# Graph network kernel: constants, edge sort, node table and scatter merged into one block, and two last columns left out of each gather

## What was changed

The blocks for constants, for the sort by `dst`, for the weights and for the scatter become one block, `place_edges`. VectorE first counts the bins alone: 25 compare-and-multiply passes that add up their own result (`accum_out`), with neither scan nor predicated copy. The ranks follow from the counts, and the place of each edge in its bin is now found cut by cut beside the scatter (`locate`), in one first cut of 8 columns and then cuts of 16, with scans over bins and columns and a running base per bin. The node table is made in turns 52 to 77 of the scatter, two bins a turn. The ranks' lists for `dst` are made behind cut 6, the weights behind cut 4. The sort by `src` keeps its scans (`scan_src`), with its positions in cuts of 32. In all seven passes the last two columns, which hold no edge, are no longer gathered.

```diff
+CUT = tuple(range(0, TC, MAXCUT)) + (TC,)
 NCUTS = len(CUT) - 1
-EARLY = 4
+DCUT = 16
+DCUTS = (0, 8) + tuple(range(8 + DCUT, TC, DCUT)) + (TC,)
+NDCUTS = len(DCUTS) - 1
+SORT = (4, 5, 5, 6)
+TABLES, LISTED, ONE = 5, 304, 460
+VALUE, HOT = 112, 6
+NODES = 7
+RANKED_AT, SRC_AT, NODES_FROM = 12, 64, 52
+RANKED_BEHIND = 6
+SHELF = 4
+WEIGHTS_BEHIND = 4
...
+def count_dst(c, s, dve):
+
+
+    st = Steps(dve, c.dve)
+    dve.wait_ge(s.key_loaded["dst"].sem, s.key_loaded["dst"].n + 32)
+    halves_of_key(c, s, dve, "dst")
+    masks = (s.mask, s.run)
+    for b in range(NB // 2):
+        if b >= 2:
+            st.wait(but=1)
+        st(dve.scalar_tensor_tensor(in_halves(masks[b % 2]), in_halves(s.pair), float(b), s.value, ALU.is_equal, ALU.mult,
+                                    accum_out=s.nch[:, b:b + 1]))
+    st.wait()
+    two_counts(c, s, dve)
+    bins_known(c, s, dve)
+    fields_of_key(c, s, dve, "dst")
+    dve.wait_ge(s.key_loaded["src"].sem, s.key_loaded["src"].n + 32)
+    fields(c, s, dve, "src", "dst", s.ends[:, :, 0], s.ends[:, :, 1])
+    dve.wait_ge(c.dve.sem, c.dve.n)
+    dve.sem_inc(s.ends_ready.sem, 1)
+
+
...
+
...
     st = Steps(dve, c.dve)
-    st(dve.tensor_scalar(s.ki[:, :], key[:, :], 7, None, ALU.arith_shift_right))
-    st(dve.tensor_scalar(s.kl[:, :], key[:, :], P - 1, None, ALU.bitwise_and)).wait()
-    st(dve.tensor_copy(binf[:, :], s.ki[:, :]))
-    st(dve.tensor_copy(lof, s.kl[:, :])).wait()
...
+def locate(c, s, dve, cut):
+
...
+    t, n = DCUTS[cut], DCUTS[cut + 1] - DCUTS[cut]
...
+    bins, base, wide = sort_rows(c, SORT)
+    halves = lambda ap: ap.rearrange("p (a e) -> p a e", a=2)
+    hot = c.ps[:, HOT:HOT + 2, 0:NB // 2 * n]
+    area = lambda i: s.tab[:, i * DCUT * NB:i * DCUT * NB + n * NB]
+    run_, one_, two_ = area(0), area(1), area(2)
+    run = run_.rearrange("p (b t) -> p b t", t=n)
...
+    past, step, place = small(8)[:, 0:n], small(9)[:, 0:n], small(10)[:, 0:n]
+    st(dve.tensor_tensor(as_bins(hot), in_banks(s.binf[:, t:t + n].unsqueeze(1).broadcast_to([P, NB, n])),
+                         in_banks(columns(bins)), ALU.is_equal)).wait()
+    for a in range(2):
+        st(dve.tensor_tensor_scan(halves(run_)[:, a, :], halves(s.reset[n])[:, a, :], hot[:, a, :], 0.0, ALU.mult, ALU.add))
+    st(dve.tensor_tensor(as_bins(halves(two_)), as_bins(hot), in_banks(columns(s.dst_both)), ALU.mult)).wait(but=1)
+    st(dve.tensor_tensor(run, run, columns(base), ALU.add)).wait(but=1)
+    st(dve.tensor_reduce(both, by_column(two_), AX.X, ALU.add)).wait(but=1)
+    st(dve.tensor_tensor(halves(one_), halves(run_), hot, ALU.mult)).wait(but=1)
+    st(dve.tensor_copy(both_i, both)).wait(but=1)
+    st(dve.tensor_reduce(low, by_column(one_), AX.X, ALU.add)).wait(but=1)
+    st(dve.tensor_scalar(parts_i[:, 0, :], both_i, SPLIT_BITS, None, ALU.arith_shift_right))
+    st(dve.tensor_scalar(parts_i[:, 1, :], both_i, int(SPLIT) - 1, None, ALU.bitwise_and)).wait()
+    st(dve.tensor_scalar(past, low, -1.0, None, ALU.add))
+    st(dve.tensor_copy(parts, parts_i)).wait()
+    st(dve.scalar_tensor_tensor(step, parts[:, 0, :], float(P), parts[:, 1, :], ALU.mult, ALU.subtract))
+    st(dve.tensor_tensor(place, past, parts[:, 1, :], ALU.add)).wait(but=1)
+    st(dve.scalar_tensor_tensor(step, past, 0.0, step, ALU.is_lt, ALU.mult)).wait()
+    dve.tensor_tensor(s.pos_i[:, t:t + n], place, step, ALU.add).then_inc(s.located.sem, 1)
+    st(dve.tensor_copy(base, run[:, :, n - 1])).wait()
+
+
 def sort_rows(c, banks):
 
 
     return (c.ps[:, banks[1], 128 + i * NB:128 + (i + 1) * NB] for i in range(3))
 
...
-    spare = c.rows[:, :, :, :].rearrange("p h j w -> p (h j w)")[:, 0:2 * G8 * PW].rearrange(
-        "p (h j w) -> p h j w", h=2, j=G8)
+    spare = s.spare.rearrange("p (h j w) -> p h j w", h=2, j=G8)
     slot = lambda q: c.pay[:, q % RING, :, :] if q % RING < 2 else spare[:, q % RING - 2, :, :]
     hid = s.prod[0:64, :, :].rearrange("p j a -> p (j a)")[:, 0:2048].rearrange("p (h b n) -> p h b n", h=2, b=2)
     width = lambda q, b: min(512, size(q) * P - 512 * b)
+    shelf = lambda g: s.ex2[0][:, 2 * G8 * P + g % 2 * SHELF * D:2 * G8 * P + (g % 2 + 1) * SHELF * D].rearrange(
+        "p (n w) -> p n w", w=D)
+    shelves = -(-NB // SHELF)
+    nodes_at = lambda q: [k for k in (2 * (q - NODES_FROM), 2 * (q - NODES_FROM) + 1) if 0 <= k <= NB]
+    stored_at = lambda g: NODES_FROM + (min(NB, (g + 1) * SHELF) + 1) // 2 + 4
+    node_turned, node_made = c.ps[:, NODES, 0:P], c.ps[:, NODES, P:P + D]
 
     with nc.Block() as block:
...
+            sp.wait_ge(s.tails.sem, 6)
+            for dst, src in s.first_weights:
+                sp.dma_start(dst, src).then_inc(s.x_loaded.sem, 16)
+            for dst, src in s.weights:
+                sp.dma_start(dst, src).then_inc(c.load.sem, 16)
+            sp.dma_start(c.x[:, 0:NT - 1, :], tiles(A["x"][0:(NT - 1) * P, :], NT - 1, D)).then_inc(s.x_loaded.sem, 16)
+            sp.dma_start(c.x[0:LASTN, NT - 1, :], A["x"][(NT - 1) * P:N, :]).then_inc(s.x_loaded.sem, 16)
+            for q in range(3, turns):
+                edge_scalars(q)
+                for g in range(shelves):
+                    if stored_at(g) == q:
+                        store(g)
...
                                          s.fc2[:, :], start=True, stop=True)
                     last.then_inc(m.w_mm.sem, 1)
+
+            def node(k):
+                if k == 0:
+                    pe.wait_ge(s.located.sem, s.located.n + NDCUTS)
+                    pe.wait_ge(s.x_loaded.sem, s.x_loaded.n + 16 * (len(s.first_weights) + 2))
+                if k:
+                    pe.wait_ge(m.back.sem, m.back.n + k)
+                if k >= 2:
+                    pe.wait_ge(m.taken.sem, m.taken.n + k - 1)
+                if k:
+                    pe.matmul(node_made, s.ut4[:, (k - 1) % 4, 0:P], s.lin1[:, :], start=True,
+                              stop=True).then_inc(m.multiplied.sem, 1)
+                if k < NB:
+                    pe.transpose(node_turned, c.x[:, k, :], c.ident[:, :]).then_inc(m.turned.sem, 1)
...
+            pe.wait_ge(s.fc_scaled.sem, s.fc_scaled.n + 1)
             hidden(0)
             for q in range(turns):
                 if q + 1 < turns:
                     hidden(q + 1)
                 weights(q)
-                if q == RING:
-                    ranked_pe(c, s, pe, "dst", 0, (4, 5, 6, 7))
-                if q == SCG // 2:
-                    sort_pe(c, s, pe, "src", (4, 5, 6, 7))
-                    ranked_pe(c, s, pe, "src", 1, (4, 5, 6, 7))
+                if q == 0:
+                    sort_pe(c, s, pe, "dst", SORT)
+                if q == RANKED_AT:
...
+                    ranked_pe(c, s, pe, "dst", 0, SORT)
+                if q == SRC_AT:
+                    sort_pe(c, s, pe, "src", SORT, 1)
+                    ranked_pe(c, s, pe, "src", 1, SORT)
+                for k in nodes_at(q):
+                    node(k)
 
         @block.vector
         def _(dve):
+            clear_tails(c, s, dve)
+            scale_fc(c, s, dve)
+            count_dst(c, s, dve)
+            bins_ranked(c, s, dve, "dst", SORT)
...
+                locate(c, s, dve, cut)
+                if cut == WEIGHTS_BEHIND:
+                    ready_weights(c, s, dve)
+                if cut == RANKED_BEHIND:
+                    ranked(c, s, dve, "dst", 0, SORT)
+                    dve.wait_ge(c.dve.sem, c.dve.n)
+            scan_src(c, s, dve)
+            bins_ranked(c, s, dve, "src", SORT, 1)
+            ranked(c, s, dve, "src", 1, SORT)
             for cut in range(NCUTS):
-                positions(c, s, dve, "dst", cut, (4, 5, 6, 7))
-                if cut == EARLY - 1:
-                    ranked(c, s, dve, "dst", 0, (4, 5, 6, 7))
-            sort_dve(c, s, dve, "src", (4, 5, 6, 7))
-            ranked(c, s, dve, "src", 1, (4, 5, 6, 7))
-            for cut in range(NCUTS):
-                positions(c, s, dve, "src", cut, (4, 5, 6, 7))
+                positions(c, s, dve, cut)
             st = Steps(dve, c.dve)
             dve.wait_ge(c.dve.sem, c.dve.n)
             st(dve.tensor_copy(s.run[:, :], s.key["dst"][:, :])).wait()
@@ -671,21 +773,43 @@
                                                     scale=s.attr[:, q * G8 + 4 * b + j, 0:1])
                     last.then_inc(m.copied.sem, 1)
 
-            act.wait_ge(s.prefilled.sem, s.prefilled.n)
-            act.wait_ge(s.attr_loaded.sem, s.attr_loaded.n)
+            def node(k):
+                if k < NB:
+                    act.wait_ge(m.turned.sem, m.turned.n + k + 1)
+                    nc.scalar.activation(s.ut4[:, k % 4, 0:P], node_turned, ACT.Copy).then_inc(m.back.sem, 1)
+                if k:
...
-                    c.hold(pool, s.located, s.located.n + CUT.index(q * G8) + 1)
+                if q * G8 in DCUTS:
+                    c.hold(pool, s.located, s.located.n + DCUTS.index(q * G8) + 1)
                 c.hold(pool, m.copied, m.copied.n + 2 * q + 2)
```

(187 more changed lines are left out.)

205 lines of the change are left out of this document (60 added, 145 removed).

## What the kernel has to compute

```python
edge_index = jnp.stack([src, dst])
x = _layernorm(x + _L0_gnn_ref(x, node_vec1, src, dst, edge_attr_4, edge_attr_8, ...), axis=-1)  # weights by an MLP of edge_attr_8
x = _layernorm(x + _L1_gnn_ref(x, edge_index, ...), axis=-1)   # four GCN convolutions
x = _layernorm(x + _L2_gnn_ref(x, src, dst, ...), axis=-1)     # mean over edge_src of rows[edge_dst]
x = _layernorm(x + _L3_gnn_ref(x, ..., edge_index), axis=-1)   # GAT, softmax over each dst
# the form that all four share:
msg = h[src] * norm[:, None]
out = jax.ops.segment_sum(msg, dst, num_segments=n_nodes)
```

## Where the time went without the edit

| | |
|---|---|
| median of three runs | 8418.5 us (8417.85 to 8419.08) |
| profiled execution | 8423.03 us, span 8421.2 us |
| GpSimd (POOL) busy | 6042.4 us, 72% of the span |
| VectorE (DVE) busy | 5678.2 us, 67% |
| TensorE (PE) busy | 5596.3 us, 66% |
| ScalarE (ACT) busy | 3349.2 us, 40% |
| mean granted TensorE clock | 0.773 |

### One profiled run, no edit

The page is one execution under the profiler, slowest core; times in us unless marked ns, Lnnn a source line. Parts: engine busy times, 40 slices in busy tenths (PEclk is TensorE's granted clock), DMA queues, the critical chain, the costliest instruction groups (busy, mean ns, idle before and its releaser), DMA issues. The chain is left out here.

```text
span 8421.2 us, 105716 instructions
## 1 busy us (share of the span) xinstructions
PE 5596.3 (66%) x23206; PEld 3877.0 (46%) x23206; DVE 5678.2 (67%) x15211; ACT 3349.2 (40%) x10636; POOL 6042.4 (72%) x6427
## 2 busy tenths in 40 slices
PE   5777746666666666776667775666655555788885
PEld 3444423333444444444444443444444444667664
DVE  8959138888666666666666665555544444888887
ACT  2333347777455552333333332000001111666665
POOL 2777767777677777777777777777777776766664
PEclk6555558888788888999899998888765666777877
DMA  2111144444222224444444445444433322211111
GB/s 75 59 57 59 59 117 119 119 119 120 74 63 63 63 61 143 119 119 118 125 132 119 119 119 130 124 116 116 116 84 62 62 61 56 53 48 49 49 48 38
DMA packets 632208, 749.11 MB, mean 89 GB/s; under 512 B 257044, under 2 KB 490152, under 8 KB 631448
## 3 DMA queue, kind: packets, MB, share of 16 engines
q0 software_dynamic: 239808, 572.66, 23.8%
q1 hardware_dynamic: 391496, 169.55, 8.0%
q10 hardware_dynamic: 272, 0.14, 0.0%
HBM read 617.05 MB, written 124.77 MB: 88 GB/s over the span
## 5 line engine op out<-in xcount | busy, mean ns | idle before, releaser
L824 DVE TENSOR_TENSOR acc<-acc,ps 128x256 f32 (+3 forms) x4704 | 1761.3, 374 | 1550.9 <-PE ps L1862 1254.2
L1145 POOL DMA_INDIRECT rows<-table_gcn,index_dst x1984 | 1889.1, 952 | 671.7 <-issue 570.9
L1862 PE MATMUL ps<-rows,hot 128*128 128x256 f32 (+2 forms) x5536 | 1506.2, 408 | 1254.3 <-DMA rows<-table_gcn,index_dst 467.6
L1862 PEld LDWEIGHTS ps<-rows,hot 128*128 128x128 f32 x5536 | 1097.3, 244 | 1652.6 <-issue 719.7
L1756 ACT ACTIVATE ut<-u,fld 128x128 f16<-128x128 f16 x1568 | 541.9, 392 | 1532.9 <-DVE u L1804 1531.8
L1145 POOL DMA_INDIRECT rows<-table_gat,index_dst x832 | 784.9, 943 | 379.6 <-issue 239.3
L1145 POOL DMA_INDIRECT rows<-table_mean,index_src x784 | 741.3, 946 | 249.2 <-issue 234.4
L1145 POOL DMA_INDIRECT rows<-table_lin,index_dst x784 | 739.9, 944 | 247.5 <-issue 234.7
L1114 PE MATMUL ps<-prod,hot 128*128 128x257 f32 x1568 | 592.1, 494 | 365.6 <-DVE acc L824 197.2
L1847 PE MATMUL ps<-prod,ut 128*128 128x392 f16 x3136 | 741.2, 365 | 0.0
L1145 POOL DMA_INDIRECT hot_v<-table_gcn,index_dst x576 | 548.3, 952 | 175.5 <-issue 163.6
(11 more groups left out here) (428 smaller groups left out, 11017.7 us busy)
## 6 DMA issues: line engine op xcount, KB each, us to landing
fld<-dst_rows SPq DMA_DIRECT2D x98, 544.0 KB
rows<-table_gcn,index_dst POOLq DMA_INDIRECT x1984
table_gcn<-acc SPq DMA_DIRECT2D x147, 128.0 KB
fld<-left_rows SPq DMA_DIRECT2D x147, 128.0 KB
pay<-dst_rows SPq DMA_DIRECT2D x832, 1.0 KB
rows<-table_gat,index_dst POOLq DMA_INDIRECT x832
rows<-table_lin,index_dst POOLq DMA_INDIRECT x784
rows<-table_mean,index_src POOLq DMA_INDIRECT x784
```

Source lines behind the costliest of these rows:

```text
L824: c.nc.vector.tensor_tensor(to, to, product, ALU.add).then_inc(c.added.sem, 1)
L1145: pool.indirect_dma_start(to(q, j), None, table, bass.IndirectOffsetOnAxis(ap=c.idx[k][:, t:t + 1], axis=0)).then_inc(c.gathered[q % per]. ...
L1862: pe.matmul(c.ps[:, bank(q, j), 0:used], c.hot[:, r % 2, j, :], row_of(c, s, r, j, used), start=True, stop=True).then_inc(c.mm.sem, 1)
```

## A guess before measuring

The prediction took GpSimd's issue of the scatter to set the end where the change acts: 8418.5 - 90 (earlier first write) - 15 (fewer gathers) = 8313.5 us, rounded to 8313, range 8295 to 8345 us.

## Measured

The kernel now needs 1.1% less time.

| | before | after |
|---|---|---|
| median | 8418.17 us (four runs, 8416.84 to 8419.08) | 8325.76 us (four runs, 8325.14 to 8329.01) |
| span of the profiled execution | 8421.2 us | 8324.4 us |
| VectorE busy | 5678.2 us | 5815.8 us |
| GpSimd busy | 6042.4 us | 6033.9 us |
| mean granted TensorE clock | 0.773 | 0.837 |

The ratio is 0.9888, with a 95% interval of 0.9877 to 0.9900: 92.4 us less. In the profiled executions the difference is 96.8 us.

The account below looks back on a forecast made before the run.

Parts of the forecast that it names:

- this stretch has a fixed length and only its start counts: Scatter: GpSimd's issue of 782 writes, 1.27 us apart, sets the end; its length stays and only when it begins matters.
- set the start at 54 us: Scatter: first write near 54 us instead of 144.4, so 90 us go.
- had the counts ready at 34 us: Before the scatter: keys near 6 us, preparing about 3, 25 passes without scans 24, giving counts at about 34 us.
- 13 us to the sums, ranks and fields: Between counts and first locate: the first payload's matmuls, ranks and fields take about 13 us more.
- of which I count 15: Seven passes: gathers issue about 1.3 us apart; two fewer in each save up to 18 us, 15 counted.
- VectorE stays ahead: Beside the scatter, after the second cut: VectorE's extra 225 us fit into 264 idle at the end plus its earlier start.
- 10 forecast: A 16-column locate on VectorE takes about 10 us, against 20 us for the scatter of 16 columns.
- the ten small steps: Within a 16-column locate: small steps beside six passes (0.94 us each) and two scans (0.9 each), about 10 us together.
- The named danger: Locates cost 14 us, not 10; TensorE waits at turn 64, scatter stalls 165 us: 8480 us; slower given 0.02.
- the node table's 4 us or so of handshakes a turn: Node table beside the scatter: adds about 4 us a turn to TensorE and ScalarE, which the ring should take.

## Afterwards

### Why the prediction was right, and where it was off

The forecast was 8313 us with a range of 8295 to 8345; the measured time is 8325.76.

**The main cause: GpSimd's scatter starts 88.8 us sooner and is as long as before.** It issues 782 indirect writes one after another, 1.27 us apart, and ran from 144.4 to 1136.7 us before and from 55.6 to 1049.2 after, with 1.8 us in all of waiting for payload or places in the kernel after. The prediction said that this stretch has a fixed length and only its start counts, and set the start at 54 us. With 25 scans and predicated copies put back into the counting the first write came 71.5 us later and the kernel took 70 us more; with the first SiLU, GpSimd's memsets and the copies of the `src` fields moved out of the way of the sums and counts it came 10.5 us sooner and took 11.2 us less (8315.83 against 8327.05 us on one chip). The time follows the first write nearly one to one in both directions.

**The terms of the start.** Of the 88.8 us the counting without scans gives 69.4 (91.8 to 22.4 us), the start before the counts 8.6 (5.4 by the merged setup, the rest by preparing fewer fields of the keys there, part of which moved behind the counts), and ranks, fields, weights and block ends 10.8. The prediction had the counts ready at 34 us; they were at 31.45. It gave 13 us to the sums, ranks and fields, which took 17: ScalarE took the first SiLU only after a wait that ends with the counts, so TensorE did 3.6 us of the next payload's matmuls and 3.8 us of the first's ahead of the sums, and VectorE idled 6.7 us. With ScalarE taking that SiLU before the wait, the first write came 6.5 us sooner. The two misses nearly cancel, which is luck: the start came out 1.6 us from the forecast.

**The gathers were sized too large.** The step was that the passes issue gathers 1.3 us apart, so that two fewer in each of seven save up to 18 us, "of which I count 15". Measured are about 7: 7.3 us with only the gathers left out of the kernel before (ratio 0.9992, 0.9983 to 1.0001) and 7.5 us when they were put back into the changed kernel. Neither is clear of noise, but 15 us lie just outside the first interval, which ends at some 14. The two profiles put it at 9.3. Within the message layer the last gather does come 2.6 us sooner. Behind it VectorE still works off the last groups for some 13 us, and the next pass starts only 1.7 us sooner. In attention the last gather comes 3.5 us sooner and 118 us pass from it to the end (116 before), so that 1.4 us are left. That the work behind the gathers is the reason was not tried by a run. By the runs this term makes 8 of the 13 us between forecast and result; the first write came 1.6 us later than the forecast 54, the scatter ran 1.3 us longer, and the rest is no larger than the spread of the runs.

**VectorE stays ahead, as said.** A 16-column locate takes 9.8 us (10 forecast) against 20 us of scatter. The reductions, which read across the columns, are slower than assumed (1.48 us over 800 elements, against 0.98 for the other passes); the ten small steps, which the forecast's sum leaves 2.6 us, took 1.5 and made up for it. VectorE idled 93.9 us at the end of the block, 263.7 before.

**The named danger was real, its place was wrong.** The prediction put the risk of a slow locate at turn 64, where it had TensorE wait for the `src` counts, and priced it by VectorE's delay less some 30 us of slots. At turn 64 TensorE did not wait; VectorE waited 16.1 us for it there. TensorE waits sooner: at turn 52, before the first bin of the node table, for the last of all cuts. In the changed kernel it stood 17.3 us there, and the payloads made ahead covered it. With each locate 2 us slower it stood 111.7 us, the scatter stalled 79, and nearly all of the gain was lost (ratio 0.9992); moving the turn of the `src` counts to 71 changed nothing, moving the node table to turn 64, and the `src` counts to 72, brought the time back to 8329.99 us. With untouched locates and the table begun at turn 46 the kernel took 48.3 us more. So the room was not the 94 us that VectorE idles at the block's end but about 16: 33 covered, less 17 used. The step that the node table's 4 us or so of handshakes a turn would be taken by the ring held for the turns themselves, and left out the wait in front of them.

**The clock is no part of it.** The granted clock in the scatter went from 0.50 to 1.00, but the scatter kept its length (992.3 and 993.6 us). With the scans and copies put back the granted clock was 1.00 there too, and the kernel was 23.7 us faster than before: as much as its first write, 17.3 us sooner, and the gathers' 7 us give, with nothing left for the clock.

### What to carry to other kernels

When one engine's issue sets a stretch, look for what its first instruction waits for: a pass that only counts can release it, and the rest can be found piece by piece beside it. Before adding work to an engine with spare time at the end of a block, list every wait of the others on it, with the turn at which each falls; the tightest of them, counted with what the ring has filled ahead, is the room there is. A transfer left out at the end of a pass can be worth less than its issue time, here about half: look first at what still has to be worked off behind it.

### What the runs showed of the hardware

VectorE's two scalings of the small weights, 8x64 and 64x128, took 2.29 and 2.25 us while GpSimd's memset of 2176 columns ran (4.84 to 6.74 us), and ended with it. With the memsets run first they took 0.19 and 0.21 us. In the kernel after, the counts began at 9.09 us, with the memsets run first at 7.00. The Trainium skill (SBUF — State Buffer, section "SBUF: two separate sides") says that VectorE in a two-port mode and GpSimd share a pair of ports under an exclusive lock, so that the later one blocks for the whole instruction. The traces agree with it: both scalings end within 0.1 us of each other, just behind the memset, and take a tenth of the time without it. In the kernel before, where they run at 123.7 us with GpSimd idle, they took 0.18 and 0.21 us. The order of GpSimd's work was changed together with two other orders, of which the first SiLU's alone left them slow (2.45 and 2.40 us) and the `src` fields come later; a run with the memsets moved alone is missing.

TensorE's granted clock, in windows of the trace before (stretch, length, TensorE busy, granted clock, DMA share, GB/s):

```profile
60.00:80.00 20.00, 12.05 (x70) 0.90 0.39 112
80.00:100.00 20.00, 0.00 (x0) 0.50 0.00 0
...
300.00:1137.00 837.00, 577.34 (x1592) 0.50 0.17 58
```

and after:

```profile
0.00:30.00 30.00, 3.67 (x4) 1.00 0.57 150
...
300.00:1050.00 750.00, 559.54 (x1566) 1.00 0.19 63
```

Before, the granted clock was 1.00 in the first 30 us, 0.90 from 60 to 80 us, 0.50 (1.2 GHz) in the 20 us in which TensorE did nothing, and still 0.50 at the end of the scatter. After, it was 1.00 (2.4 GHz) from the start on, though TensorE was busy for only 3.67 of the first 30 us, and stayed there through the scatter. The first layer's matmuls (8x512) had a median of 1056 ns in both. Since ends of matmuls are modelled in these records, this equality alone does not show how long they really took; the unchanged scatter shows that it did not matter.
